# Macaron transformer block on one core: expert choice in three parts, 48 unread matmuls ahead of the owner sums, y loads ahead of the fills

**Profiler page.** One profiled execution on the slowest core, in us unless ns is written; L12 is line 12 of the kernel. 1 busy time (PEld: TensorE's weight loads), 2 busy tenths in 40 slices (PEclk: granted clock), 3 DMA queues, 4 the chain that ended last, 5 costly groups with the idle time before them and its releaser, 6 DMA issues. The chain is left out here.

```text
span 1274.1 us, 23457 instructions
## 1 busy us (share of the span) xinstructions
PE 1030.9 (81%) x6726; PEld 636.6 (50%) x6726; DVE 857.1 (67%) x2599; ACT 644.3 (51%) x1318; POOL 602.0 (47%) x758
## 2 busy tenths in 40 slices
PE   1847998881878479999999999999987559988850
PEld 1326987771767323333333333333275239977750
DVE  5584444432999498989998998899267664444437
ACT  1503554442766406766666666666864305544520
POOL 1926777773998502222222222222204917777750
PEclk9957999995999759999999999999988859999975
DMA  6702222213465511111111111100004402222239
GB/s 220 245 0 73 96 98 98 99 72 101 128 191 171 163 66 46 63 59 60 57 58 56 57 51 59 59 35 2 1 2 127 142 9 95 91 94 97 97 105 343
DMA packets 84521, 117.46 MB, mean 92 GB/s; under 512 B 11806, under 2 KB 64812, under 8 KB 81328
## 3 DMA queue, kind: packets, MB, share of 16 engines
q1 hardware_dynamic: 63424, 75.04, 18.3%
q0 software_dynamic: 13632, 33.59, 7.8%
q10 hardware_dynamic: 7344, 7.34, 1.6%
HBM read 75.48 MB, written 43.78 MB: 94 GB/s over the span
## 5 line engine op out<-in xcount | busy, mean ns | idle before, releaser
L1306 ACT ACTIVATE a_probs<-a_ps_s 128x1024 f32<-128x1024 f32 (+3 forms) x384 | 294.3, 813 | 173.2 <-PE a_ps_s L1338 171.9
L1221 POOL TENSOR_SCALAR_AFFINE_SELECT a_probs<-a_probs 128x256 f32<-128x256 f32 x256 | 102.5, 406 | 369.8 <-ACT a_probs L1306 367.0
L1239 DVE CUSTOM_DVE_ANT_0 a_unused<-a_ps_m,const_sb 128x128 bf16<-128x128 f32 (+3 forms) x512 | 234.2, 485 | 26.7 <-PE a_ps_m L1323 16.7
L1323 PE MATMUL a_ps_m<-st_k,st_q 96*128 96x512 bf16 (+3 forms) x768 | 219.7, 344 | 23.8 <-PEq L157 16.5
L358 POOL DMA_INDIRECT v_sb<-xn_dram,f_token_i x142 | 145.4, 1024 | 100.7 <-issue 68.8
L1241 DVE TENSOR_REDUCE a_max_a<-a_ps_m 128x1 f32<-128x512 f32 x256 | 175.8, 687 | 14.3 <-PE a_ps_m L1323 13.9
L1338 PE MATMUL a_ps_s<-st_q,st_k 98*128 98x512 bf16 (+3 forms) x768 | 180.8, 329 | 1.5 <-ACT a_probs L1306 1.4
L495 DVE TENSOR_TENSOR f_h<-f_ps_gu,f_sg 128x176 f32<-128x176 f32 x142 | 48.5, 342 | 176.7 <-ACT f_sg L563 175.6
L1323 PEld LDWEIGHTS a_ps_m<-st_k,st_q 96*128 96x128 bf16 x768 | 67.9, 98 | 196.1 <-DVE a_max_a L1241 55.7
L1351 PE MATMUL a_ps_ctx<-a_probs,a_v_st 128*32 128x512 f32 (+3 forms) x1536 | 163.6, 498 | 1.3 <-POOL a_probs L1221 0.6
L363 POOL DMA_INDIRECT y_dram<-v_sb,f_pair_i x142 | 143.6, 1011 | 43.4 <-issue 40.1
(11 more groups left out here) (180 smaller groups left out, 2035.9 us busy)
## 6 DMA issues: line engine op xcount, KB each, us to landing
xn_dram<-v_sb SPq DMA_DIRECT2D x64, 128.0 KB, 4.3
p_yb<-y_dram SPq DMA_DIRECT2D x32, 256.0 KB, 2.8
v_sb<-y_dram SPq DMA_DIRECT2D x32, 256.0 KB, 5.8
st_q<-qk_dram SPq DMA_DIRECT2D x16, 384.0 KB
st_k<-qk_dram SPq DMA_DIRECT2D x16, 384.0 KB
qk_dram<-st_rT_hi SPq DMA_DIRECT2D x16, 256.0 KB, 2.8
qk_dram<-st_rT_mid SPq DMA_DIRECT2D x16, 256.0 KB, 3.1
qk_dram<-st_rT_lo SPq DMA_DIRECT2D x16, 256.0 KB, 4.0
```

What stands on the lines that cost most here:

```text
L1221: pool.affine_select(out=tri, in_=tri, compare_op=ALU.is_ge, fill=zero, base=0, pattern=[[0, 2], [1, P]], channel_multiplier=-1).then_inc( ...
L1239: dve.tensor_tensor_reduce(unused[:, bank, 0:nk], ps, cst("mask")[:, HALF - nk:HALF], 1.0, NEG, ALU.add, ALU.max, at).then_inc(taken, 1)
L1306: act.activation(probs[:, s % 4, :, 0:nq], ps_s[s % 2][:, :, 0:nq], ACT.Exp, scale=float(HD) ** -0.5).then_inc(exp_done, 1)
L1323: pe.matmul(ps_m[bank][:, 0:nk], q_st[b][0:MAX_ROW, h, P * i:P * i + P], k_st[b][0:MAX_ROW, h, k0:k0 + nk], start=True, stop=True).then_in ...
```

**Timings so far.**

- Time, median of 3 runs: 1274.49 us (1272.66 to 1275.88)
- The profiled execution's own time: 1275.83 us
- Its span in the trace: 1274.1 us
- Mean granted PE clock: 0.904 of full
- Busy: PE, VectorE, ScalarE, GpSimd: 1030.9, 857.1, 644.3, 602.0 us
- FFN 1, projection, attention start at about: 27, 294, 447 us
- FFN 2 starts at about: 972 us

**Reference program.**

```python
logits = x @ gate_w.T
probs = jax.nn.softmax(logits, axis=-1)
top_w, sel = jax.lax.top_k(probs, 2)
top_w = top_w / jnp.sum(top_w, axis=-1, keepdims=True)
w_te = zeros((t, e)).at[arange(t)[:, None], sel].add(top_w)
g = einsum('td,edf->tef', x, w_gate)
u = einsum('td,edf->tef', x, w_up)
h = silu(g) * u
out = einsum('tef,efd->td', h * w_te[:, :, None], w_down)
```

**Patch.** Constants: `past` holds, for an empty slot, a row number of its own behind the real rows; y_dram grows to (64 + 71) x 128 rows. gate_sb is padded from 8 to 32 columns.

Routing: `logits` now makes, for each of four tiles, a 32-column product of 128 tokens into its own 32 partitions (8 matmuls instead of 2), so that VectorE copies 128 x 128 and PE turns four tiles back with one transpose, one iteration late instead of two. The choice becomes `choose_two(t0, t1)`, called for tiles 0 to 15 before iteration 5 of VectorE's loop, 16 to 23 before iteration 7, and 24 to 31 behind the loop. The two casts of L403 and L404 move in front of the loop.

Slots: of the mix weights only the gap stays, just ahead of the lots; the rest stands behind the last lot. After the two rank matmuls PE does 48 matmuls of 256 bf16 columns into two turn banks; nobody reads the results. GpSimd no longer clears xg, and both indirect DMAs lose their bound: empty slots gather some real row and scatter to the rows behind.

Projection and attention: yb moves into the last k and q stack and has 8 buffers; six y loads go out first; `stacks.fill` moves to attention, behind the six loads of stack 2, and PE waits for it at the first second unit.

The diff, cut to its core:

```diff
+GP = 32
 SLOT_TILES = TOPK * NT + E - 1
 LOT = 16
+WARM = 48
...
+    put("past", TOPK * T + 1 + p[:, None] + P * np.arange(SLOT_TILES)[None, :])
...
-        ps_y = [pb(f"ps_y{i}", [P, D]) for i in range(2)]
+        ps_y_banks = pb("ps_y", [P, 2, 2 * D])
+        ps_y = [ps_y_banks[:, i, 0:D] for i in range(2)]
         ps_turn = [bank[:, :, :] for bank in ps_xT + ps_hT_bank]
 
-        ps_lgT = [bank[0:E, :] for bank in ps_gu]
-        ps_lg = ps_y[0][:, 0:NT * E].rearrange("p (t e) -> p t e", e=E)
+        ps_lgT = [bank[:, 0:P] for bank in ps_gu]
+        ps_logits = ps_y_banks[:, :, :].rearrange("p y (t e) -> p (y t) e", e=GP)
+        ps_lg = ps_logits[:, :, 0:E]
...
-            pool.memset(xg, 0.0).then_inc(pool_init, 1)
-            pool.wait_ge(pool_init, 1)
             pool.wait_ge(slots_ready, 1)
 
-            last_token, last_pair = pool.to_reg(T - 1), pool.to_reg(TOPK * T - 1)
-
             def gather(slot, token):
-                pool.indirect_dma_start(xg[:, slot, :], None, xn_dram, bass.IndirectOffsetOnAxis(ap=token, axis=0),
-                                        bounds_check=last_token, oob_is_err=False).then_inc(gathered[slot], 16)
+                pool.indirect_dma_start(xg[:, slot, :], None, xn_dram, bass.IndirectOffsetOnAxis(ap=token, axis=0)).then_inc(gathered[slot], 16)
 
             def scatter(j, slot, pair):
                 pool.wait_ge(y_out, j + 1)
-                pool.indirect_dma_start(y_dram, bass.IndirectOffsetOnAxis(ap=pair, axis=0), y_sb[:, slot, :], None,
-                                        bounds_check=last_pair, oob_is_err=False).then_inc(scattered[slot], 16)
+                pool.indirect_dma_start(y_dram, bass.IndirectOffsetOnAxis(ap=pair, axis=0), y_sb[:, slot, :], None).then_inc(scattered[slot], 16)
...
+            def choose_two(t0, t1):
+
+                of, by_tile = slice(t0, t1), [P, t1 - t0, E]
+                below = cst("below").unsqueeze(1).to_broadcast(by_tile)
+
+                def over_experts(x):
+                    return x.unsqueeze(2).to_broadcast(by_tile)
+
+                def choose(c, logits):
+
+                    own.then_wait(dve.tensor_reduce(best[:, c, of], logits, AX.X, ALU.max))
+                    own.then_wait(dve.tensor_tensor(is_best[:, of, :], logits, over_experts(best[:, c, of]), ALU.is_equal))
+                    own.then_wait(dve.tensor_tensor(is_best[:, of, :], is_best[:, of, :], below, ALU.mult))
+                    own.then_wait(dve.tensor_reduce(chosen[:, c, of], is_best[:, of, :], AX.X, ALU.min))
+                    own.then_wait(dve.tensor_tensor(hot[:, c, :, of].rearrange("p e t -> p t e"), below, over_experts(chosen[:, c, of]), ALU.is_equal))
+
+                dve.wait_ge(lg_ready, t1 // 4)
+                choose(0, ps_lg[:, of, :])
+                own.then_wait(dve.scalar_tensor_tensor(others[:, of, :], hot[:, 0, :, of].rearrange("p e t -> p t e"), NEG, ps_lg[:, of, :], ALU.mult, ALU.add))
+                choose(1, others[:, of, :])
+                dve.tensor_tensor(hot_sum[:].rearrange("p (e t) -> p e t", e=E)[:, :, of], hot[:, 0, :, of], hot[:, 1, :, of], ALU.add).then_inc(hot_ready, 1)
+
+            own.inc(dve.tensor_copy(before_bf[:], cst("before")))
+            own.then_wait(dve.memset(ones_bf[:], 1.0))
             for i in range(NT // 4 + 1):
+                if i == 5:
+                    choose_two(0, 16)
+                if i == 7:
+                    choose_two(16, 24)
                 for u in range(4):
                     if i < NT // 4:
                         copy_turned(4 * i + u)
                     if u == 1 and i > 0:
                         copy_logits(i - 1)
-            own.inc(dve.tensor_copy(before_bf[:], cst("before")))
-            own.then_wait(dve.memset(ones_bf[:], 1.0))
-
-            by_tile = [P, NT, E]
-            below = cst("below").unsqueeze(1).to_broadcast(by_tile)
-
-            def over_experts(x):
-                return x.unsqueeze(2).to_broadcast(by_tile)
-
-            def choose(c, logits):
-
-                own.then_wait(dve.tensor_reduce(best[:, c, :], logits, AX.X, ALU.max))
-                own.then_wait(dve.tensor_tensor(is_best[:], logits, over_experts(best[:, c, :]), ALU.is_equal))
-                own.then_wait(dve.tensor_tensor(is_best[:], is_best[:], below, ALU.mult))
-                own.then_wait(dve.tensor_reduce(chosen[:, c, :], is_best[:], AX.X, ALU.min))
-                own.then_wait(dve.tensor_tensor(hot[:, c, :, :].rearrange("p e t -> p t e"), below, over_experts(chosen[:, c, :]), ALU.is_equal))
-
-            dve.wait_ge(lg_ready, NT // 4)
-            choose(0, ps_lg)
-            own.then_wait(dve.scalar_tensor_tensor(others[:], hot[:, 0, :, :].rearrange("p e t -> p t e"), NEG, ps_lg, ALU.mult, ALU.add))
-            choose(1, others[:])
-            dve.tensor_tensor(hot_sum[:].rearrange("p (e t) -> p e t", e=E), hot[:, 0, :, :], hot[:, 1, :, :], ALU.add).then_inc(hot_ready, 1)
-            dve.tensor_tensor(gap[:], best[:, 1, :], best[:, 0, :], ALU.subtract).then_inc(gap_ready, 1)
-            dve.wait_ge(egap_ready, 1)
-            own.then_wait(dve.tensor_scalar(den[:], egap[:], 1.0, None, ALU.add))
-            own.then_wait(dve.reciprocal(gap[:], den[:]))
-            own.inc(dve.tensor_scalar(w_mix[:, 0, :], gap[:], 0.5, None, ALU.mult))
-            own.inc(dve.scalar_tensor_tensor(w_mix[:, 1, :], egap[:], 0.5, gap[:], ALU.mult, ALU.mult))
+            choose_two(24, NT)
...
+            dve.tensor_tensor(gap[:], best[:, 1, :], best[:, 0, :], ALU.subtract).then_inc(gap_ready, 1)
...
+            dve.wait_ge(egap_ready, 1)
+            own.then_wait(dve.tensor_scalar(den[:], egap[:], 1.0, None, ALU.add))
+            own.then_wait(dve.reciprocal(gap[:], den[:]))
+            own.inc(dve.tensor_scalar(w_mix[:, 0, :], gap[:], 0.5, None, ALU.mult))
+            own.inc(dve.scalar_tensor_tensor(w_mix[:, 1, :], egap[:], 0.5, gap[:], ALU.mult, ALU.mult))
+
             dve.wait_ge(owner_ready, 1)
             in_tile = ps_owner[:, SLOT_TILES:2 * SLOT_TILES]
-            own.then_wait(dve.tensor_scalar(empty[:], in_tile, 0.0, EMPTY, ALU.is_equal, ALU.mult))
+            own.then_wait(dve.scalar_tensor_tensor(empty[:], in_tile, 0.0, cst("past"), ALU.is_equal, ALU.mult))
             own.then_wait(dve.scalar_tensor_tensor(low[:], in_tile, -1.0, empty[:], ALU.add, ALU.add))
             own.then_wait(dve.tensor_tensor(pair_i[:], ps_owner[:, 0:SLOT_TILES], low[:], ALU.add))
-            dve.tensor_scalar(token_i[:], pair_i[:], 1, None, ALU.logical_shift_right).then_inc(slots_ready, 1)
+            dve.tensor_scalar(token_i[:], pair_i[:], 1, T - 1, ALU.logical_shift_right, ALU.bitwise_and).then_inc(slots_ready, 1)
...
-                    mm = pe.matmul(ps_lgT[i % 2], gate_sb[:, k, :], xnT[:, i % 2, k, :], start=(k == 0), stop=(k == KD - 1))
+                    for u in range(4):
+                        mm = pe.matmul(ps_lgT[i % 2][GP * u:GP * (u + 1), :], gate_sb[:, k, :], xnT[:, i % 2, k, u * P:(u + 1) * P],
+                                       start=(k == 0), stop=(k == KD - 1), skip_group_check=True)
                 mm.then_inc(logits_done, 1)
 
             def turn_back(i):
                 pe.wait_ge(lgT_ready, i + 1)
-                for u in range(4):
-                    mm = pe.transpose(ps_lg[:, 4 * i + u, :], lgT[:, i % 2, u * P:(u + 1) * P], ident[0:E, 0:E])
-                mm.then_inc(lg_ready, 1)
-
-            for i in range(NT // 4 + 2):
+                pe.transpose(ps_logits[:, 4 * i:4 * i + 4, :].rearrange("p t e -> p (t e)"), lgT[:, i % 2, :], ident).then_inc(lg_ready, 1)
+
+            for i in range(NT // 4 + 1):
                 for u in range(4):
                     if i < NT // 4:
                         turn(4 * i + u)
-                    if u == 1 and 0 < i <= NT // 4:
+                    if u == 1 and i > 0:
                         logits(i - 1)
-                if i >= 2:
-                    turn_back(i - 2)
-
-            pe.wait_ge(hot_ready, 1)
+                if i >= 1:
+                    turn_back(i - 1)
+
+            pe.wait_ge(hot_ready, 3)
             pe.matmul(ps_before.rearrange("p e t -> p (e t)"), before_bf[:], hot_sum[:], start=True, stop=True)
             pe.matmul(ps_total.rearrange("p e t -> p (e t)"), ones_bf[:], hot_sum[:], start=True, stop=True).then_inc(ranks_ready, 1)
 
+            for n in range(WARM):
+                pe.matmul(ps_turn[n % 2].rearrange("p k s -> p (k s)"), before_bf[:], hot_sum[:], start=True, stop=True)
...
-YB = 4
+YB = 8
...
+        whole_q, whole_k = [[sb(f"{qk}{i}", [P, HG, S]) for i in range(RING)] for qk in "qk"]
+        self.q, self.k = [[whole[0:ROWS, :, :] for whole in stack] for stack in (whole_q, whole_k)]
+
+        self.before_last = [whole[RING - 1][:, :, :].rearrange("p h s -> p (h s)").bitcast(F32).rearrange("p (y c d) -> p y c d", c=TOPK, d=D)
+                            for whole in (whole_q, whole_k)]
...
```

(16 more changed lines are left out.)

26 lines of the change are left out of this document (12 added, 14 removed).

**Outcome.** Change in run time: -1.5%.

Timed against the kernel before on the same chip, the changed kernel took 1255.16 us (median of 4 runs, 1253.0 to 1256.2) where the kernel before took 1274.3 us. The ratio is 0.9848, with a 95% interval of 0.9828 to 0.9867: 19 us less. The forecast was 1257 us, and two of its three terms, the merge's start and the choice with the mix weights, came out close to their size. The largest, 10.4 us from the owner matmuls, came to nothing, and two edits that it put at nothing, the DMAs without bounds and the eight y buffers, gave more than that in its place. The total is right by errors that cancel, and so by luck.

The account below looks back on a forecast made before the run. It took GpSimd's gather and scatter issues, and the routing chain before them, to bound the FFNs. Owner matmuls 10.4, merge 4.7 and choice with mix weights 1.9 made 17.0 us: 1258.8 us profiled, median 1257 us, range 1236 to 1270.

Parts of the forecast that it names:

- the merge's start: Projection: six y loads go out first and the fills move to attention, so merging starts earlier; gain 4.7 us.
- the choice with the mix weights: Routing: choice ends later, but mix weights leave the path, so scans start 1.3 and 0.8 us earlier; 1.9 us net.
- the owner matmuls: Slots stage: at full clock, 64 pairs take 11.8 us instead of 17.05; gain 5.2 us per FFN, 10.4 us in two.
- the DMAs without bounds: Expert part's gathers and scatters: no change taken; bounds from 0.1 us less to 0.02 us more per issue.
- the eight y buffers: Projection: more buffers make loads wait for merges less often; put at nothing.
- At full clock I take half, 0.133 us: Slots stage: an owner matmul pair, 0.266 us at half clock, would take half that at full clock.
- rival (b): Slots stage: clock is up but the owner pace stays, perhaps set by operand reads; 1267 us, chance 0.12.
- The 48 unread matmuls: Ahead of the first lot: 7.0 us inside 9.1 us of PE idle time, raising the clock and leaving a 2 us pause.
- rival (a): Slots stage: clock falls again in the pause or thin lots; 1267 us, or 1270 if unread matmuls stay cold; chance 0.15.
- Rival (c): Routing: waits in the choice shrink with its parts, 2 x 5.8 us more gained; 1246 us, chance 0.14.
- The tail: Routing, from last logits to the choice: 1.4 us instead of 3.17 us, with 0.6 us for the logits.
- rival (d): Expert part: issues get cheaper without a bound, 0.1 us each, 28 us in all; 1229 us, chance 0.16.

Follow-up runs that it names:

- the kernel with near columns: Changed kernel with undivided choice, no unread matmuls, and the owner matmuls' moving columns 4 elements apart instead of 16: ratio 0.9697 to the kernel before.
- the groups at 8 and 16: Changed kernel plus groups of 64 unread matmuls; in these, weights and columns both 8 or both 16 elements apart: 0.234 and 0.239 us a pair.

**Why the prediction came out right, step by step.**

**The owner matmuls: 10.4 us forecast, 0 measured.** The step that failed is "At full clock I take half, 0.133 us". It assumed that the array set the pace of 0.266 us for 142 columns. The prediction had the contrary row in hand in its rival (b), 1.9 ns a column where half clock needs 0.83, and gave it 0.12; a pace more than twice what the half clock explains should have made it the forecast. The pace is the moving columns': 0.232 us for 128 of them 16 elements apart, 0.056 us contiguous, and the kernel with near columns got 5.3 us back in each FFN at a clock of 0.50. The Trainium skill (Advanced Engine Details and Errata, "SBUF Cachelines") has full performance where consecutive accesses stay in one 16-byte line, and wants at least two hits on a line. By that rule bf16 elements 8 apart are as bad as 16; the groups at 8 and 16 agree (0.234 and 0.239 us). Elements 4 apart hit a line twice, which by that rule would be enough; but that group took 0.118 us, at 1.00 as at half clock, and the contiguous one 0.056 us at 1.00. Where they differ, the measurement decides.

**The 48 unread matmuls: cost right, use wrong.** 7.6 and 8.1 us against the forecast 7.0 and a cover of 9.1 us. The clock came up and outlived the pause of 1.9 us, as written. That it fell in the lots was in rival (a), though not that it would fall with PE full.

**Choice and mix weights: 1.9 us forecast, 1.86 us at the scans in both FFNs together, 2.1 us at the gathers.** Parts one and two paid GpSimd's waits in full (3.3 and 2.8 us over their free costs of 4.4 and 3.45 us), as the row on L418 and the Trainium skill's rule (SBUF — State Buffer, "SBUF: two separate sides") had it; L409 of part two ended at 65.12 us, just behind GpSimd's subtraction of the split (65.00 us). Part three paid 0.6. Rival (c) did not happen. That the choice would end later "in spite of its parts" was right; that undoing the parts alone is worth 8 us was not drawn from it. The tail took 2.05 us, not 1.4: the last logits took 1.08 us, not 0.6, which is what these sixteen products take at 0.50 (0.65 us at 1.00). Ahead of them PE had stood idle for 4.9 us, waiting for VectorE's copies behind part two, and the clock fell in that pause, at about 64.5 us. With the choice in one part the last logits ran at 1.00 in 0.64 us and the tail took 1.5 us, as forecast. So the 0.6 us is one more price of the division.

**The merge's start: 4.7 us forecast, 5.25 us measured,** 3.8 of it the fills and 1.5 the loads ahead. The last operation of the first four tiles' statistics started 9.8 us after the start of the stage instead of 14.6 us. The fills cost nothing that shows in attention: from its first instruction to the last statistics before FFN 2 the two traces differ by 0.06 us.

**"Eight y buffers make loads wait for merges less often: nothing."** Wrong by 4.4 us between the two traces, 3.4 us by the kernel with four buffers. The prediction looked only at the wait for a free buffer and not at SyncE's queue, where y loads stand behind stores and stack loads. GpSimd, busy nine tenths, cannot catch up what it loses there, and that row was the argument of the step before.

**The issues: "I take no change", 11.4 us measured.** No row showed an issue without a bound, and the midpoint was put at nothing. The bound of 0.1 us less held, at two and a half times what was measured: 0.055 us and 0.025 us, 0.040 us in the mean. The sum of rival (d) was 28 us; at the measured durations it is 142 times 0.080 us, 11.4 us. The prediction had named the sign itself, "I am wrong if the issue spacing changes", and it changed, from 1.32 to 1.28 us. Since all of these stand on the path, this was the term that most needed a middle value of its own.

**Setup: "below 0.2 us", 0.8 us measured,** with its cause open.

In sum, between the traces: start 5.25, slots 2.12 (0.85 + 1.27), issues 11.51 and y loads 4.39 make 23.27 us; the rest of the list above (+0.86, -0.80, -0.06, -0.37) takes 0.37 us off, and 22.9 us remain. The medians say 19. Against 17.0 us forecast, 10.4 us did not come and 15.8 us (11.4 + 4.4) came that were put at nothing: the time was met by luck, and of the sum's terms only the merge's start and the choice with the mix weights held.

**What to carry to other kernels.**

Before a higher clock is worth anything, divide a matmul's pace by its columns: if it is above what the clock at hand explains, look at the spacing of the moving operand first. Here one layout change gave 10 to 13 us and 48 matmuls gave none. Where an engine issues hundreds of transfers on the path, the form of the instruction deserves its own test. And work split up to hide it in a loop must have room there: 9.5 us of choice became 18 us next to GpSimd's split, whose instructions VectorE's waited for part by part, and the undivided one is 8 us faster. With those lessons the kernel takes 0.9697 of the time before (1237.4 us).

**What the runs showed of the hardware.**

- Moving operands in bf16, 128 columns a product: 0.056 us contiguous (at 1.00), 0.118 us at 4 elements, 0.234 us at 8, 0.232 us at 16. At 4 and 16 the pace is the same at granted clocks of 1.00 and 0.50. Weights spread by 16 add only 0.006 us to contiguous columns.
- The granted clock fell from 1.00 to 0.50 with PE full, in products whose columns were 16 or 8 elements apart (at about 107.2 and 144.8 us of that trace), and rose again in products at 4 (at about 138 us).
- An indirect DMA with a bound takes 1024 ns (gather) and 1011 ns (scatter) on GpSimd, without one 969 and 986 ns, whether rows are skipped or not.
- VectorE's small operations can be held up beside GpSimd as well: a cast of 8 elements with one operand took 0.98 instead of 0.17 us and ended at 72.67 us, GpSimd's instruction beside it at 72.64 us.
